# Decoder layer, self-attention stage: VectorE's order around POOL's multiplication, row norms two tiles ahead, two pieces of work on ScalarE

**Trace summary.** One profiled execution on the slowest core, in us unless ns is written; L12 is line 12 of the kernel. 1 busy time (PEld: TensorE's weight loads), 2 busy tenths in 40 slices (PEclk: granted clock), 3 DMA queues, 4 the chain that ended last, 5 costly groups with the idle time before them and its releaser, 6 DMA issues.

```text
span 882.9 us, 26528 instructions
## 1 busy us (share of the span) xinstructions
PE 787.6 (89%) x9276; PEld 650.5 (74%) x9308; DVE 691.8 (78%) x2067; ACT 578.9 (66%) x1348; POOL 453.3 (51%) x441
## 2 busy tenths in 40 slices
PE   3888888888888889899989999999999979999996
PEld 3666666666666666788878888888788868888862
DVE  4889999999999997688987878888878965644425
ACT  2566666666666666577777777777677667666635
POOL 5466666655665665232325353535253537775543
PEclk9799999999999999999999999999999989999998
DMA  7499999300000000000000000000000047767736
GB/s 257 81 142 143 146 144 143 37 0 0 0 0 0 0 0 3 6 7 7 6 10 24 13 27 12 25 12 25 10 24 13 20 122 216 234 203 237 225 127 235
DMA packets 69392, 64.79 MB, mean 73 GB/s; under 512 B 5702, under 2 KB 54985, under 8 KB 69168
## 3 DMA queue, kind: packets, MB, share of 16 engines
q1 hardware_dynamic: 62592, 51.42, 30.3%
q0 software_dynamic: 4624, 9.61, 3.1%
q10 hardware_dynamic: 2080, 2.49, 0.9%
HBM read 35.37 MB, written 28.58 MB: 72 GB/s over the span
## 4 chain that ended last, share of the span: by engine, by line
PE 36%; DVE 34%; issue 14%; POOL 8%; ACT 4%; DMA 2%; DVEq 1%; SPq 1%; ACTq 0%; POOLq 0%
POOL rq L539 7%; PE bank L1778 6%; PE bank L1674 5%; DVE ssq L948 4%; DVE L L984 4%; PE bank L1475 4%; PE bank L1477 3%; PE bank L1476 3%; PE bank L1788 3%; DVE VBD L399 3%; DVE arena L961 2%; DVE VBD L977 2%; PE bank L1662 2%; PE bank L1649 2%; PE bank L1768 2%
## 5 line engine op out<-in xcount | busy, mean ns | idle before, releaser
L399 ACT COPY VBD<-bank 64x512 f32<-64x512 f32 x192 | 111.2, 579 | 28.1 <-PE bank L1477 25.4
L539 POOL TENSOR_TENSOR rq<-ssq,mhalf 128x17 f32<-128x17 f32 x32 | 98.3, 3070 | 48.3 <-DVE ssq L948 48.3
L576 POOL TENSOR_TENSOR PR<-PR,rL 128x1024 f32<-128x1024 f32 x32 | 60.9, 1904 | 107.9 <-DVE rL L1085 107.7
L544 POOL TENSOR_TENSOR PR<-PR,rL 128x1024 f32<-128x1024 f32 x32 | 61.1, 1908 | 88.5 <-DVE rL L986 88.5
L638 POOL DMA_INDIRECT zbuf<-PT,KT x71 | 69.7, 982 | 40.1 <-ACT PT L882 27.6
L628 POOL DMA_INDIRECT xbuf<-xg,slot x64 | 64.9, 1015 | 35.2 <-DVE xg L1280 22.7
L1406 DVE SCALAR_TENSOR_TENSOR stage<-bank,b_now,early 128x128 f32<-128x128 f32 x142 | 43.4, 346 | 50.5 <-ACT early L874 50.4
L1778 PE MATMUL bank<-xT,w_now 128*128 128x128 f32 x568 | 75.7, 276 | 1.6 <-DMA w_now<-in_wl 1.5
L1778 PEld LDWEIGHTS bank<-xT,w_now 128*128 128x128 f32 x568 | 72.4, 198 | 2.2 <-issue 2.1
L1674 PE MATMUL bank<-VBD,PT 128*64 128x128 f32 x1024 | 64.7, 280 | 3.2 <-ACT PT L790 3.2
L1674 PEld LDWEIGHTS bank<-VBD,PT 128*64 128x64 f32 x1024 | 56.8, 139 | 11.8 <-ACT PT L790 9.8
(11 more groups left out here) (253 smaller groups left out, 2400.8 us busy)
## 6 DMA issues: line engine op xcount, KB each, us to landing
w_now<-in_wl SPq DMA_DIRECT2D x71, 256.0 KB
xbuf<-blank SPq DMA_DIRECT2D x1, 17160.0 KB, 133.1
KT<-xbuf SPq DMA_DIRECT2D x71, 65.0 KB
VBD<-zbuf SPq DMA_DIRECT2D x4, 512.0 KB, 4.9
out<-X SPq DMA_DIRECT2D x8, 256.0 KB, 2.3
cT<-in_ctxT ACTq DMA_DIRECT2D x16, 96.0 KB, 2.0
zbuf<-PT,KT POOLq DMA_INDIRECT x71, 3.8
wl_sb<-in_wl POOLq DMA_DIRECT2D x1, 1024.0 KB, 9.1
```

Of the source, the lines that this page charges most:

```text
L399: u = copy(VBD[h * SEQ:(h + 1) * SEQ, p, s, lo:lo + blocks, :], bank[CHUNK_BANK[c]][s * SEQ:(s + 1) * SEQ, :].rearrange("k (a d) -> k a d" ...
L539: nc.gpsimd.tensor_tensor(rq[:, :], ssq[:, :], mhalf[:, 0:HEADS + 1], ALU.pow).then_inc(a["pow"], 1)
L544: nc.gpsimd.tensor_tensor(v, v, rL[:, p, :].unsqueeze(2).broadcast_to([P, HEADS, SEQ]), ALU.mult)\
L576: nc.gpsimd.tensor_tensor(v, v, rL[:, p, :].unsqueeze(2).broadcast_to([P, HEADS, SEQ]), ALU.mult)\
```

**Timings so far.**

| | before |
|---|---|
| time, median of 3 runs | 883.96 us (883.76 to 885.06) |
| the profiled execution | 884.67 us, its span 882.9 us |
| busy, share of the span: PE, PEld, DVE, ACT, POOL | 89%, 74%, 78%, 66%, 51% |
| 60 to 380 us: busy us of PE, PEld, DVE, ACT, POOL | 275.05, 215.63, 285.67, 207.69, 188.32 |
| granted clock of that stretch | 1.00 |
| POOL power of 17 sums, L539 | x32, mean 3070 ns |
| VectorE xn, L936 | x32, mean 1540 ns |
| VectorE update of X, L1015, in 60 to 360 us | x29, mean 254 ns |
| VectorE dummy copy, L362, in 60 to 360 us | x81, mean 154 ns |
| chain that ended last, share of the span: PE, DVE, issue, POOL, ACT | 36%, 34%, 14%, 8%, 4% |

**Task.**

```python
xn = layernorm(x, g1)
q = xn @ Wq.T                       # 16 heads of 64
k, v = split(xn @ Wkv.T)            # one head of 64 each
q, k = l2norm(q * 16) * 4, l2norm(k) * 4
attn = softmax(where(causal_mask, max_neg, q @ k.T))
out = layernorm((attn @ v) @ Wout.T, g2)
x = layernorm(x + out)
```

**Modification.** On VectorE, `xn` is written two tiles ahead (`ln_b` at -2, was -1), and it and the update of X (`tail_c`) stand ahead of the value blocks and `softmax`; statistics of tile i+2 stand on both sides of `sums`. The three statistics chains are interleaved, and the one-element copies behind a wait (`dve_wait`) are gone. The scaled key `kn` and the value blocks of the second sequence (two of four copies) are written by ScalarE. In the code it looks like this (the removed lines of the functions that were split are left out):

```diff
@@ ScalarE
                 if later(t, 2):
-                    act.wait_ge(a["v"], t - 1)
+                    act.wait_ge(a["v0"], t - 1)
+                    act.wait_ge(a["v1"], t - 1)
                 nc.scalar.activation(vS[:, p, :], bank[1][:, DH:2 * DH], ACT.Copy).then_inc(a["vS"], 1)
...
+            def k_norm(t, p):
+                act.wait_ge(a["cap"], t + 1)
+                if later(t, 1):
+                    act.wait_ge(a["knT"], t)
+                nc.scalar.activation(kn[:, :, :], bank[1][:, 0:DH].unsqueeze(1).broadcast_to([P, PB, DH]), ACT.Copy,
+                                     scale=rinv[:, HEADS:HEADS + 1]).then_inc(a["kn"], 1)
+
+            def v_bd(t, p):
+                act.wait_ge(a["vS"], t + 1)
+                if later(t, 2):
+                    act.wait_ge(a["o"], 2 * (t - 1))
+                for h in range(2):
+                    v = nc.scalar.copy(VBD[h * DH:(h + 1) * DH, p, 1, 0, h * DH:(h + 1) * DH], vS[SEQ:2 * SEQ, p, :])
+                v.then_inc(a["v1"], 1)
...
                 stage_of(lambda t, q: exp_half(t, q, 1), i, p, 1)
+                stage_of(k_norm, i, p, 0)
                 stage_of(lambda t, q: o_T(t, q, 0), i, p, 2)
                 stage_of(lambda t, q: o_T(t, q, 1), i, p, 2)
+                stage_of(v_bd, i, p, 1)
@@ VectorE
-        def dve_wait(sem_, value):
-
-            nc.vector.wait_ge(sem_, value)
-            nc.vector.tensor_copy(seen[:, 1:2], seen[:, 0:1])
...
+            def ln_stats(t, p):
                 V.bn_stats(st[:, :], X[:, bass.ds(t, 1), :].rearrange("q a d -> q (a d)")).then_inc(a["stats"], 1)
-                dve_wait(a["stats"], 3 * t + 1)
+
+            def ln_wait(t, p):
+                dve.wait_ge(a["stats"], 3 * t + 1)
+
+            def ln_var(t, p):
                 V.bn_aggr(mv[:, p, :], st[:, :]).then_inc(a["stats"], 1)
                 dve.wait_ge(a["stats"], 3 * t + 2)
                 V.tensor_scalar(ve[:, p, :], mv[:, p, 1:2], EPS, None, ALU.add).then_inc(a["stats"], 1)
...
-                dve.wait_ge(a["vS"], t + 1)
-                if later(t, 1):
-                    dve.wait_ge(a["knT"], t)
-                V.tensor_scalar(kn[:, :, :], bank[1][:, 0:DH].unsqueeze(1).broadcast_to([P, PB, DH]),
-                                rinv[:, HEADS:HEADS + 1], None, ALU.mult).then_inc(a["kn"], 1)
...
-                for s in range(PB):
-                    for h in range(2):
-                        v = V.tensor_copy(VBD[h * DH:(h + 1) * DH, p, s, 0, h * DH:(h + 1) * DH],
-                                          vS[s * SEQ:(s + 1) * SEQ, p, :])
-                v.then_inc(a["v"], 1)
+                for h in range(2):
+                    v = V.tensor_copy(VBD[h * DH:(h + 1) * DH, p, 0, 0, h * DH:(h + 1) * DH], vS[0:SEQ, p, :])
+                v.then_inc(a["v0"], 1)
...
@@ VectorE, ahead of the loop
             ln_b(0, 0)
+            ln_b(1, 1)
@@ VectorE, body
-                stage_of(ln_b, i, p, -1)
+                stage_of(ln_stats, i, p, -2)
+                stage_of(ln_wait, i, p, -2)
                 stage_of(sums, i, p, 0)
-                stage_of(ln_a, i, p, -2)
-                stage_of(tail_b, i, p, 4)
+                stage_of(ln_var, i, p, -2)
+                stage_of(z_stats, i, p, 4)
+                stage_of(y_stats, i, p, 3)
                 if isinstance(i, int) and 2 <= 2 * i + 1 < ALL_SPLITS:
                     split_slice(2 * i + 1)
-                stage_of(tail_a, i, p, 3)
+                stage_of(z_wait, i, p, 4)
+                stage_of(y_wait, i, p, 3)
                 stage_of(x_lo, i, p, -1)
+                stage_of(z_mean, i, p, 4)
+                stage_of(y_mean, i, p, 3)
+                stage_of(z_var, i, p, 4)
+                stage_of(y_scale, i, p, 3)
                 stage_of(normalise, i, p, 0)
+                stage_of(tail_c, i, p, 4)
+                stage_of(ln_b, i, p, -2)
                 stage_of(v_bd, i, p, 1)
                 stage_of(softmax, i, p, 1)
-                stage_of(tail_c, i, p, 4)
@@ TensorE, values
-                pe.wait_ge(a["v"], t + 1)
+                pe.wait_ge(a["v0"], t + 1)
+                pe.wait_ge(a["v1"], t + 1)
```

More of the change, by code:

```diff
@@ L88, in decoder @@
         causal = sb("causal", [P, HEADS // 2, SEQ], BF16)
-        seen = sb("seen", [P, 2])
         ones = sb("ones", [P, 1])
@@ L250, in decoder @@
         a = {n: sem("a_" + n) for n in (
-            "stats", "rstd", "xn", "xT_ps", "xT", "xhi", "xlo", "kv", "q", "sq", "vS", "v", "ssq", "pow",
+            "stats", "rstd", "xn", "xT_ps", "xT", "xhi", "xlo", "kv", "q", "sq", "vS", "v0", "v1", "ssq", "pow",
             "cap", "qn", "kn", "knT", "kT", "qT_ps", "qT", "s", "exp", "sum", "norm", "pT_ps", "pT",
@@ L907, in _ @@
             V = nc.vector
-            V.memset(seen[:, :], 0.0)
             V.memset(VBD[:, :, :, 0, :], 0.0).then_inc(zeroed, 1)
@@ L923, in vo_split @@
                  .then_inc(b["vo_lo"], 1)
-            def ln_a(t, p):
+            def ln_stats(t, p):
                 V.bn_stats(st[:, :], X[:, bass.ds(t, 1), :].rearrange("q a d -> q (a d)")).then_inc(a["stats"], 1)
-                dve_wait(a["stats"], 3 * t + 1)
+            def ln_wait(t, p):
+                dve.wait_ge(a["stats"], 3 * t + 1)
+            def ln_var(t, p):
                 V.bn_aggr(mv[:, p, :], st[:, :]).then_inc(a["stats"], 1)
@@ L930, in ln_a @@
                 V.tensor_scalar(ve[:, p, :], mv[:, p, 1:2], EPS, None, ALU.add).then_inc(a["stats"], 1)
+            def ln_a(t, p):
+                ln_stats(t, p)
+                ln_wait(t, p)
+                ln_var(t, p)
             def ln_b(t, p):
@@ L986, in softmax, with y_stats, y_wait, y_mean @@
                 V.reciprocal(rL[:, p, :], L[:, :]).then_inc(a["sum"], 1)
-            def tail_a(t, p):
+            def y_stats(t, p):
                 dve.wait_ge(a["yS"], t + 1)
                 V.bn_stats(st2[:, :], yS[:, :]).then_inc(a["y1"], 1)
-                dve_wait(a["y1"], 3 * t + 1)
+            def y_wait(t, p):
+                dve.wait_ge(a["y1"], 3 * t + 1)
+            def y_mean(t, p):
                 V.bn_aggr(mv2[:, :], st2[:, :]).then_inc(a["y1"], 1)
+            def y_scale(t, p):
                 dve.wait_ge(a["y1"], 3 * t + 2)
@@ L996, in tail_a, with z_stats @@
                                        op0=ALU.subtract, op1=ALU.mult).then_inc(a["yn"], 1)
-            def tail_b(t, p):
+            def z_stats(t, p):
                 dve.wait_ge(a["yrstd"], t + 1)
@@ L1007, in tail_b, with z_wait, z_mean, z_var @@
                 V.bn_stats(st3[:, :], r1[:, :]).then_inc(a["z1"], 1)
-                dve_wait(a["z1"], 3 * t + 1)
+            def z_wait(t, p):
+                dve.wait_ge(a["z1"], 3 * t + 1)
+            def z_mean(t, p):
                 V.bn_aggr(mv3[:, :], st3[:, :]).then_inc(a["z1"], 1)
+            def z_var(t, p):
                 dve.wait_ge(a["z1"], 3 * t + 2)
@@ L1096, in b_stats @@
                 V.bn_stats(st3[:, :], r2[:, :]).then_inc(b["z1"], 1)
-                dve_wait(b["z1"], 3 * t + 1)
+                dve.wait_ge(b["z1"], 3 * t + 1)
                 V.bn_aggr(mv3[:, :], st3[:, :]).then_inc(b["z1"], 1)
@@ L1217, in pick_which @@
             def pick_which(g):
-                dve_wait(f["top"], GT * (g + 1))
+                dve.wait_ge(f["top"], GT * (g + 1))
                 for k in range(GT):
```

**After the run.** The edit saved 4.1% of the run time.

| | before | after |
|---|---|---|
| time, median of 8 runs each | 883.86 us | 847.62 us |
| ratio of the times, 95% interval | | 0.9585 (0.9564 to 0.9606) |
| the profiled execution | 884.67 us, span 882.9 us | 843.86 us, span 842.1 us |
| one tile of the steady part | 10.54 us | 9.08 us |
| row sums of tiles 0, 10, 31 begin at | 14.95, 117.56, 337.06 us | 14.95, 110.11, 299.98 us |

The account below looks back on a forecast made before the run. Self-attention was taken as bound by the POOL loop and TensorE's work, each falling from 10.53 to 9.0 us a tile; plus 0.25 us for ScalarE, about 9.3. Saving 1.2 us over 31 tiles: 884 - 37 = 847 us, range 837 to 864.

Parts of the forecast that it names:

- That xn is held by POOL's multiplication: Self-attention, VectorE: xn takes 1.58 us while POOL multiplies the weights and ends with it; a similar tensor_scalar takes 0.25 us.
- The place of xn: Self-attention, VectorE: xn goes before the multiplication is released; with the update of X it adds about 0.5 us ahead of softmax.
- POOL's loop falls to 9.0 us: Self-attention: power begins as the multiplication ends, saving 1.36 us, and VectorE saves 0.2 us net, from 10.53 us a tile.
- TensorE's own work, 9.0 us a tile: Self-attention, second loop: TensorE no longer waits for xn, up to 1.51 us off 10.53 us a tile.
- ScalarE gives back 0.25 us a tile: Self-attention: key norm and two copies, some 0.75 us, delay the squares' loop by about 0.5 us; half comes back.
- 31 tiles at the full gain: Self-attention: 1.2 us less a tile over about 31 tiles, 37 us; start, cross-attention and experts unchanged.
- The way to a slower time: Row sums stall under POOL's multiplication and ScalarE's 0.75 us lies wholly on the loop: 896 us; slower given 0.03.

**Why the prediction was right.**

The kernel went from 883.9 to 847.6 us (ratio 0.9585, 0.9564 to 0.9606), and 847 us was predicted, within 837 to 864. The mechanism was right; two of its sizes were not, and their errors cancelled; that the sum came out to the microsecond is luck.

**Main cause.** A tile of self-attention took as long as one loop between VectorE and POOL: power, cap and scaling of the queries, softmax sums, POOL's multiplication, and then the next power, which had to wait for the row sums. Before, VectorE issued the update of X and then xn behind the softmax sums. xn so began up to 0.4 us behind the multiplication and was held until that ended, 1.6 to 2.0 us instead of 0.34; the row sums stood behind xn, so POOL idled 1.36 us in every tile. Half of the gain comes from this idle time, less the 0.5 us that xn and the update of X now take ahead of the softmax sums: with the new order alone, key norm and copies back on VectorE, a tile took 9.83 us instead of 10.54 and the kernel 866.8 us. (1.36 less 0.5 would be 0.86 us; 0.71 was measured.) The other half is VectorE work taken out of the same loop: with the key norm and two value copies moved to ScalarE and nothing else, a tile took 9.87 us and the kernel 867.4 us, xn still held and POOL still idle 1.36 us. Together it was 9.08 us.

**That xn is held by POOL's multiplication** was read from one trace and is shown by a pair of runs. With xn alone put back behind the softmax sums it started 0.15 us ahead of the multiplication, took 0.35 us, and a tile took 8.89 us. With the update of X put back in front of it, xn started together with the multiplication, took 1.98 us, POOL idled 1.7 us ahead of the power, and a tile took 10.28 us. The Trainium skill says in "SBUF — State Buffer", "Who interferes with whom", that VectorE's two-port modes, which a `tensor_scalar` can enter, and GpSimd exclude each other, and that the one that issues first has the way. The traces agree as far as xn goes: 1.98 us when it started with the multiplication, 0.35 us when it started ahead. That the multiplication is blocked in its turn is hardly seen: it ran 1.95 instead of 1.90 us, though xn still ran for 0.20 us of it.

**The place of xn** was explained too narrowly. It was said that the new order puts xn ahead of the multiplication, and that it costs 0.25 us of the loop there. It need not pay that: what held it was the update of X between the reciprocal and xn. The kernel before with that update moved ahead of the softmax sums, and xn still behind them, took 857.3 us and 9.44 us a tile, about three quarters of the gain (1.10 of 1.46 us a tile) by moving one instruction of 0.25 us and keeping the loop's branch out of the way; the two were not tried apart. Written two tiles ahead or one is the same place in VectorE's order but for that branch, since the end of a body is the head of the next.

**POOL's loop falls to 9.0 us**: right. POOL's idle time of 1.36 us, less the 0.5 us for xn and the update of X ahead of the softmax, plus 0.74 us of work moved away, gave 9.0 us; 9.08 was measured. The 0.74 us was 0.67 alone and 0.75 on top of the new order.

**TensorE's own work, 9.0 us a tile**, was named as a second loop, which loses its 1.51 us of waiting for xn. The size was right: its matmuls are busy for 9.04 us of a tile before and 8.98 after. But this wait did not set the pace before. With only the key norm and two copies moved, xn still held, the wait fell to 0.8 us while POOL's idle time stayed at 1.36 us and the tile became 0.67 us shorter; and with the new order alone TensorE waited for xn no more, and a tile still took 9.83 us, its matmuls busy for 8.99. In the kernel after, both are close to full (8.98 of 9.08 us); whether a still shorter loop would gain more was not tried beyond the 8.89 us above, of which TensorE was busy for 8.84.

**ScalarE gives back 0.25 us a tile**: mis-sized, it gave back nothing that the trace shows. In the steady part of after the row sums began at 200.82 us, last released by VectorE's own statistics, and ended at 202.11; the multiplication ended at 202.13. The squares, which the sums need, do wait for ScalarE's copies:

```profile
207.02 0.40 PE L1511 MATMUL bank<-wq_hi,xT_hi 128*128 128x512 f32 x1
207.44 0.50 ACT L704 COPY VBD<-vS 64x64 f32<-64x64 f32 x2
207.96 1.08 ACT L673 ACTIVATE arena<-bank 128x512 f32<-128x512 f32 x2
208.93 0.23 ACT L676 ACTIVATE arena<-bank 128x64 f32<-128x64 f32 x1
```

They begin 0.5 us behind the first half of the projection (done at 207.42), but are done at 209.16, ahead of the multiplication (209.31), and 7.0 us behind the start of the power (202.18) where it was 7.4 us before (150.53 to 157.89). The sums then have the whole multiplication, which POOL has to finish anyway, to run in. So a steady tile gained 1.46 us where 1.2 was forecast.

**31 tiles at the full gain**: mis-sized the other way. Up to the row sums of tile 10 the gain was 7.5 us, 0.75 us a tile; from there to tile 31 it was 29.6 us. The first six xn of before took 0.26 to 0.35 us, so there was no hold-up to remove yet. And from tile 6 to tile 10 a tile of after took 9.6 to 9.9 us: four times between 71 and 105 us TensorE stands still for 0.6 to 0.9 us, where nothing in the profile releases it, as here in the middle of a group of like matmuls:

```profile
80.78 1.50 PE L1593 MATMUL bank<-arena 128*128 128x128 f32 x12
83.17 0.71 PE L1593 MATMUL bank<-arena 128*128 128x128 f32 x4 [0.89 <-issue]
```

A DMA of 17 MB keeps the queues full up to about 158 us, and packets of instructions are among its traffic in this stretch; but the pauses end by 105 us, well before that DMA does. Whether late instructions are the cause was not tried and stays open.

**The way to a slower time** was that the row sums would stall like xn. They did not: 1.29 us inside the multiplication, 1.28 us outside it.

**What to carry to other kernels.**

Where VectorE and GpSimd work at the same time, look at the instructions that begin a few tenths of a microsecond behind a long GpSimd operation and end with it: a short one moved out from in front of them, so that they start first, can be worth more than the work itself. Then find the loop that sets the pace and move work out of that; the same 0.75 us on another engine cost nothing here, because what it held up was still done before the loop came to it. And look at how full the next engine is: TensorE had 0.1 us of a tile left.

**What the runs showed of the hardware.**

- A 128x128 `tensor_scalar` from SBUF to SBUF on VectorE took 0.35 us if it began 0.15 us ahead of a 1.90 us `tensor_tensor` on GpSimd, and 1.98 us if it began with it. The GpSimd operation lost no more than 0.05 us in the first case.
- Not every copy is held: one element a partition, SBUF to SBUF, took 0.15 us inside that operation. Nor were a `tensor_reduce` of 1088 elements (1.29 us), or statistics (0.29 us).
- In the cross-attention of the kernel before, a 128x128 `tensor_tensor` with both inputs in SBUF that began inside the multiplication took 0.67 us and ended 0.14 us behind it (439.34 and 439.20), where its median is 0.29 us:

```profile
437.30 1.90 POOL L576 TENSOR_TENSOR PR<-PR,rL 128x1024 f32<-128x1024 f32 x1 [8.79 <-DVE rL L1085]
...
438.67 0.67 DVE L1094 TENSOR_TENSOR r<-r,bo_sb 128x128 f32<-128x128 f32 x1
```

- GpSimd's power of 17 values a partition, 3.07 us, held up none of these: inside it a `scalar_tensor_tensor` and a `tensor_tensor` of 128x128 with two inputs in SBUF took 0.35 and 0.29 us, a `tensor_scalar` of 128x1 0.15 us. A `tensor_scalar` of 128x128 inside it was not seen; a converting copy of 128x512 from SBUF to SBUF took 0.43 us inside it and 0.41 us outside (kernel before, 27.26 and 23.52 us).
